# Two cross-attention layers on one core: where the side jobs, the doubling and the key sums are done

**Trace summary.** One profiled execution on the slowest core, in us unless ns is written; L12 is line 12 of the kernel. 1 busy time (PEld: TensorE's weight loads), 2 busy tenths in 40 slices (PEclk: granted clock), 3 DMA queues, 4 the chain that ended last, 5 costly groups with the idle time before them and its releaser, 6 DMA issues. The chain is left out here.

```text
span 2138.7 us, 27497 instructions
## 1 busy us (share of the span) xinstructions
PE 2089.7 (98%) x8514; PEld 1520.4 (71%) x8514; DVE 1638.7 (77%) x2584; ACT 1082.3 (51%) x3401; POOL 1417.7 (66%) x1062
## 2 busy tenths in 40 slices
PE   7999999999999999999999899999999999999999
PEld 7777677777777777777777468666666666665998
DVE  4889999999999999999997765556666665642577
ACT  3565555655665556555556328543434444332433
POOL 1477787778777878788777336287877878761221
PEclk9999999999999999999999999999999999999999
DMA  3000000000000000000001310011111111101110
GB/s 134 30 15 16 29 29 15 24 21 30 16 29 15 30 29 15 15 29 30 15 11 40 135 54 1 30 44 57 45 43 55 33 58 29 44 0 52 38 53 25
DMA packets 15140, 75.64 MB, mean 35 GB/s; under 512 B 1746, under 2 KB 2114, under 8 KB 13986
## 3 DMA queue, kind: packets, MB, share of 16 engines
q1 hardware_dynamic: 14994, 73.89, 10.5%
HBM read 72.97 MB, written 0.92 MB: 35 GB/s over the span
## 5 line engine op out<-in xcount | busy, mean ns | idle before, releaser
L539 ACT ACTIVATE l_prod_act<-l_prod_act 125x128 f32<-125x128 f32 x1152 | 343.8, 301 | 353.0 <-DVE l_prod_act L714 353.0
L634 POOL TENSOR_TENSOR l_prod<-l_prod 125x256 f32<-125x256 f32 x480 | 350.4, 737 | 239.6 <-DVE l_prod L714 239.4
L971 POOL TENSOR_TENSOR l_acc<-l_acc,l_probs 125x896 f32<-125x896 f32 x160 | 346.3, 2164 | 81.4 <-ACT l_probs L918 65.9
L714 DVE TENSOR_TENSOR l_prod<-l_side,xq 125x512 f32<-125x512 f32 x480 | 325.6, 678 | 45.1 <-PE l_side L823 38.7
L993 DVE TENSOR_TENSOR l_scaled<-l_slots,rk 125x896 f32<-125x896 f32 x192 | 207.0, 1084 | 198.8 <-PE l_slots L1060 198.7
L918 ACT ACTIVATE l_probs<-l_scaled 125x896 f32<-125x896 f32 x192 | 183.1, 954 | 318.7 <-DVE l_scaled L993 293.5
L628 POOL TENSOR_TENSOR l_acc<-l_acc,l_probs 125x896 f32<-125x896 f32 x160 | 339.2, 2120 | 0.0
L557 ACT ACTIVATE l_probs<-l_slots,mask_bias 125x448 f32<-125x448 f32 x384 | 225.5, 624 | 59.7 <-PE l_slots L775 54.1
L684 DVE SCALAR_TENSOR_TENSOR top<-l_side,mask_bias,top 125x448 f32<-125x448 f32 x330 | 217.1, 666 | 8.0 <-PE l_side L806 8.0
L539 ACT ACTIVATION_READ_ACCUMULATOR l_prod_act<-l_prod_act 125x1 f32 x1152 | 219.1, 190 | 0.0
L723 DVE TENSOR_REDUCE l_msq<-l_prod 125x4 f32<-125x256 f32 x480 | 197.3, 412 | 22.3 <-POOL l_prod L634 22.3
(11 more groups left out here) (261 smaller groups left out, 4619.4 us busy)
## 6 DMA issues: line engine op xcount, KB each, us to landing
land<-in_ctxT SPq DMA_DIRECT2D x32, 750.0 KB, 4.2
l_nat<-in_ctxN SPq DMA_DIRECT2D x16, 750.0 KB
post_we<-in_experts SPq DMA_DIRECT2D x20, 384.0 KB, 3.0
spare<-in_ctxN SPq DMA_DIRECT2D x8, 750.0 KB
nat<-in_ctxN SPq DMA_DIRECT2D x8, 750.0 KB
spare<-in_wo SPq DMA_DIRECT2D x2, 2048.0 KB, 9.0
spare<-in_wqT SPq DMA_DIRECT2D x4, 512.0 KB, 8.8
mid_fac<-in_factors SPq DMA_DIRECT2D x1, 2048.0 KB, 7.6
```

Of the source, the lines that this page charges most:

```text
L539: last = act.activation(whole, whole, ACT.Copy, accum_out=msq[:, t, 4 * g + c:4 * g + c + 1])
L634: pool.tensor_tensor(buf[:, :, 0:C // 2], buf[:, :, 0:C // 2], buf[:, :, C // 2:C], ALU.add).then_inc(s.half_sum, 1)
L714: dve.tensor_tensor(to[:, :, :], bank, xt.unsqueeze(1).to_broadcast([KT, 4, C]), ALU.mult).then_inc(s.side_dve, 1)
L971: pool.tensor_tensor(acc[:, :], acc[:, :], P[t % NP][:, :], ALU.add).then_inc(s.acc, 1)
```

**Timings so far.**

| | before |
|---|---|
| median of 3 runs | 2141.82 us (2140.28 to 2142.17) |
| profiled execution | 2140.49 us, its span 2138.7 us |
| granted TensorE clock | 0.996 of full speed, the 2.4 GHz level |
| busy share of the span: TensorE, VectorE, ScalarE, GpSimd | 98%, 77%, 51%, 66% |
| an exponential's half tile (L557, ScalarE) | 624 ns |
| GpSimd's addition to `acc` in the first layer (L628) | 2120 ns |
| GpSimd's halving of an N job (L634) | 737 ns |
| VectorE's product of an N or A job (L714) | 678, 685 ns |
| VectorE's reduction of an N job (L723) | 412 ns |
| VectorE's largest scores of an M job (L684) | 666 ns |
| VectorE's reciprocal of half the sums in the second layer (L1006) | 2927 ns |
| ScalarE's adding up of an A job (L539), four copies | from 644.82 to 646.02 us |

**Reference program.**

```python
x = x + cross_attention_0(layernorm(x), ctx, mask)      # softmax(q k^T / sqrt(128)) v, 16 heads, 8 key heads
x = x + ffn_0(layernorm(x))                             # eight factors, summed
x = x + cross_attention_1(layernorm(x), ctx)            # q and k each divided by their root mean square, with gains
x = x + mixture_of_experts(layernorm(x))                # 16 experts, top 4, and a shared one
```

**Change tried.** In the first layer every tile now has two N and two A jobs (before: two or three N, and the rest A), and `STEPS` spreads all side jobs over the twelve steps. The doubling `xq = 2 nat - high` moves from one VectorE instruction at a batch's first step to GpSimd, in four parts of two passes each, during steps 5 to 8 of the batch before, into a second buffer. ScalarE's second copy of the sums, the norms and the rounded copy of the context move to other places in its order; the reciprocals and GpSimd's normalising move as well. In the second layer `acc` is split into a rounded high and low part (ScalarE, VectorE), TensorE sums the two in rounded matmuls instead of one unrounded one per half, one tile later, and the values are copied out by halves.

```diff
...
 NPROD, NPROD_ACT, LAG_N, NLOW = 4, 2, 3, 4
-BLOCKS_N = [(t, g) for t in range(NT) for g in range(3 - t % 2)]
-BLOCKS_A = [(t, g) for t in range(NT) for g in range(3 - t % 2, NG)]
+BLOCKS_N = [(t, g) for t in range(NT) for g in range(2)]
+BLOCKS_A = [(t, g) for t in range(NT) for g in range(2, NG)]
 NBLK, NBLK_A = len(BLOCKS_N), len(BLOCKS_A)
 Job = namedtuple("Job", "kind b i")
-STEPS = ["NMNMM", "MNAMNMAN", "NMANMNAM", "MNAMNMAN", "NMANMNAM", "MNAMNMA", "NAMNMAN", "MANMNA", "MANMNAN", "TANTNAN", "NNN", ""]
+STEPS = ["MNMAMNMA", "MNMAMNMA", "NMAMNMA", "NMANMA", "NMANMA", "NMANMA", "NMANMA", "NMAMNMA", "MNMANA", "NATTNA", "NANA", "NANA"]
+INVERTED = [0] * 3 + [1] * 8 + [0]
+NXQ = 4
 JOBS, STEP_JOBS = [], {}
...
                     act.wait_ge(s.scores, 2 * NT * (b - 1))
-                    act.wait_ge(s.side_pe, last_of(b - 2, "NA") + 1)
+                    act.wait_ge(s.side_pe, (job_at("A", b - 2, 5) if part == 0 else last_of(b - 2, "NA")) + 1)
                 cols = slice(0, S // NLOW) if part == 0 else slice(S // NLOW, S)
...
                 act.wait_ge((s.ld_nat0, s.ld_nat1)[b % 2], 16 * ((b + 1) // 2))
-                act.wait_ge(s.side_dve, number(last_of(b - 1, "NA"), "MTNA"))
-                act.activation(xq[:, :, :].bitcast(F32R), nat[b % 2][:, :, :], ACT.Copy).then_inc(s.nat_hi, 1)
+                if b >= 2:
+                    act.wait_ge(s.side_dve, number(last_of(b - 2, "NA"), "MTNA"))
+                act.activation(xq[b % 2][:, :, :].bitcast(F32R), nat[b % 2][:, :, :], ACT.Copy).then_inc(s.nat_hi, 1)
             def add_up(n):
...
                 act.wait_ge(s.den, 2 * b + half + 1)
-                need(act, s.o_done, 2 * b)
+                need(act, s.o_done, 2 * b - 1 + half)
                 act.activation(den[:, half, :], bank_of("D", 0, half)[:, 0:HALF], ACT.Copy).then_inc(s.den_out, 1)
...
                 for t in range(NT):
-                    if t == 1 and b > 0:
-                        sums_out(b - 1, 1)
                     for tile in tile_ahead(1, b, t):
...
                         sums_out(b - 1, 0)
+                        norms_out(b - 1)
+                    if t == 2 and b + 1 < B:
+                        nat_high(b + 1)
                     if t == NT - 1:
-                        if b + 1 < B:
-                            nat_high(b + 1)
                         if b + 2 < B:
...
                             add_up(n)
+                        if n == first_of(b, "A") and b > 0:
+                            sums_out(b - 1, 1)
                         if JOBS[n].kind == "V":
...
                 values_out(b)
-                norms_out(b)
                 if b + 2 < B:
                     context_high(b + 2, 1)
+            norms_out(B - 1)
             for half in range(2):
...
                 pool.tensor_tensor(o, o, den[:, half, :], ALU.mult).then_inc(s.o_done, 1)
+            def twice_less_high(b, part):
+
+                need(pool, s.nat_hi, b)
+                tiles = slice(NT // NXQ * part, NT // NXQ * (part + 1))
+                to, x = xq[b % 2][:, tiles, :].bitcast(F32), nat[b % 2][:, tiles, :]
+                pool.tensor_tensor(to, x, to, ALU.subtract).then_inc(s.xq, 1)
+                pool.wait_ge(s.xq, 2 * (NXQ * b + part) + 1)
+                pool.tensor_tensor(to, to, x, ALU.add).then_inc(s.xq, 1)
+
             def make_shift(b):
...
                                    ALU.mult).then_inc(s.shift, 1)
+            for part in range(NXQ):
+                twice_less_high(0, part)
             for b in range(B):
...
                         add(b, t)
-                    if b > 0 and t in (7, 11):
-                        normalise(b - 1, t // 11)
+                    if 5 <= t < 5 + NXQ and b + 1 < B:
+                        twice_less_high(b + 1, t - 5)
+                    if t == 0 and b > 1:
+                        normalise(b - 2, 1)
+                    if t == NT - 1 and b > 0:
+                        normalise(b - 1, 0)
                     if b + 1 < B:
...
                             halve(n)
+            normalise(B - 2, 1)
             for half in range(2):
...
                 dve.tensor_reduce(negmax[:, 4 * i:4 * i + 4], bank, AX.X, ALU.max, negate=True).then_inc(s.side_dve, 1)
-            def twice_less_high(b):
-
-                need(dve, s.nat_hi, b)
-                dve.scalar_tensor_tensor(xq[:, :, :].bitcast(F32), nat[b % 2][:, :, :], 2.0, xq[:, :, :].bitcast(F32),
-                                         ALU.mult, ALU.subtract).then_inc(s.xq, 1)
-
             def multiply(n):
...
                 if n == first_of(b, "N"):
-                    dve.wait_ge(s.xq, b + 1)
+                    dve.wait_ge(s.xq, 2 * NXQ * (b + 1))
                 if kind == "N":
...
                 bank = side[n % 3][0:KT, :].rearrange("p (h c) -> p h c", c=C)
-                xt = xq[:, t, :].bitcast(F32)
+                xt = xq[b % 2][:, t, :].bitcast(F32)
                 dve.tensor_tensor(to[:, :, :], bank, xt.unsqueeze(1).to_broadcast([KT, 4, C]),
...
                         add_up(JOBS[n].b, JOBS[n].i - LAG_N)
-            twice_less_high(0)
             for b in range(B):
+                inverted = 0
                 for t in range(NT):
-                    jobs = STEP_JOBS[b, t]
-                    if t == 0 and b > 0:
-                        twice_less_high(b)
-                    for at, n in enumerate(jobs):
+                    for at, n in enumerate(STEP_JOBS[b, t]):
                         side_job(n)
-                        if at == 3 and b > 0 and 2 <= t < 2 + QBLK:
-                            invert(b - 1, t - 2)
-                    if b == B - 1 and 2 <= t < 2 + QBLK and len(jobs) < 4:
-                        invert(b - 1, t - 2)
+                        if at < INVERTED[t] and b > 0:
+                            invert(b - 1, inverted)
+                            inverted += 1
                     if t == NT - 1:
...
                 act.activation(P[t % NP][:, :], scaled[t % 2][:, :], ACT.Exp).then_inc(s.probs, 1)
+            def sum_high(b):
+
+                act.wait_ge(s.acc, (NT - 1) * (b + 1))
+                need(act, s.den, b)
+                act.activation(acc_hi[:, :], acc[:, :], ACT.Copy).then_inc(s.acc_hi, 1)
+
             def values_out(b):
+                dst = m.qs[:, b, :, :].rearrange("p (a h) q -> p a (h q)", a=2)
+                act.wait_ge(s.pv_first, b + 1)
+                act.activation(dst[:, 0, :], psO[:, 0, 0:HALF], ACT.Copy).then_inc(s.o_raw, 1)
                 act.wait_ge(s.pv, NT * b + NT)
-                dst = m.qs[:, bass.ds(b, 1), :, :].rearrange("p o (a h) q -> p (o a) (h q)", a=2)
-                act.activation(dst, psO[:, :, 0:HALF], ACT.Copy).then_inc(s.o_raw, 1)
+                act.activation(dst[:, 1, :], psO[:, 1, 0:HALF], ACT.Copy).then_inc(s.o_raw, 1)
             def body(b, par, nxt, nxt2):
...
                 values_out(b)
+                sum_high(b)
             def keep_fold(i):
...
                 if t == 1:
-                    need(pool, s.den, b)
+                    need(pool, s.acc_lo, b)
                     pool.tensor_tensor(acc[:, :], P[0][:, :], P[1][:, :], ALU.add).then_inc(s.acc, 1)
...
                                   qhi[par][:, :].bitcast(F32), ALU.subtract).then_inc(s.q_lo, 1)
+            def sum_low(b):
+
+                dve.wait_ge(s.acc_hi, b + 2)
+                need(dve, s.den, b)
+                dve.tensor_tensor(acc_lo[:, :], acc[:, :], acc_hi[:, :].bitcast(F32), ALU.subtract).then_inc(s.acc_lo, 1)
+
             def invert(b):
...
             def normalise(b):
-                dve.wait_ge(s.o_raw, b + 1)
+                dve.wait_ge(s.o_raw, 2 * b + 2)
                 o = m.qs[:, bass.ds(b, 1), :, :].rearrange("p o (a h) q -> p (o a) (h q)", a=2)
...
                     if t == 0 and not start:
+                        sum_low(b - 1)
+                    if t == 1 and not start:
                         invert(b - 1)
-                    if t == 1 and not start:
+                    if t == 2 and not start:
                         normalise(b - 1)
...
             batches(dve, body)
+            sum_low(B - 1)
             invert(B - 1)
...
                         need(pe, (s.ld_nat0, s.ld_nat1)[par], 8 * (b + par))
-                        need(pe, s.o_raw, b)
+                        need(pe, s.o_raw, 2 * b - 1 if b > 0 else 0)
                         if b == 0:
...
                             pe.wait_ge(s.fold_dve, 2)
+                elif t == 0:
+                    need(pe, s.o_raw, 2 * b)
                 cols = slice(HALF * half, HALF * half + HALF)
...
                     last.then_inc(s.pv, 1)
+                elif t == NT - 1:
+                    last.then_inc(s.pv_first, 1)
             def sums(b):
-                pe.wait_ge(s.acc, (NT - 1) * (b + 1))
+                pe.wait_ge(s.acc_lo, b + 1)
                 need(pe, s.inv, 2 * b)
...
                 for half in range(2):
```

(22 more changed lines are left out.)

**Estimate beforehand.** TensorE was taken to bound both attention layers, in the first with VectorE 94% busy beside it. 2141.8 - 21 (first layer) + 3 (start) - 11 (second layer) = 2113 us, range 2098 to 2130.

**Outcome.** Run time went down by 1.6%.

The changed kernel takes 2108.21 us (2108.02 to 2109.3) against 2141.99: ratio 0.9844, 95% interval 0.9827 to 0.9861, 33.8 us faster. Its profiled span is 2106.3 us.

The account below looks back on a forecast made before the run.

Parts of the forecast that it names:

- the largest term: First layer: 1.5 of 2.1 us of TensorE stalls a batch come back, 14 x 1.5 = 21 us less.
- Where the stalls were: First layer: about 2.1 us a batch, at VectorE's 4.42 us doubling, GpSimd's last sum and in short waits during gapless VectorE work.
- room down to 68.0 us: First layer: TensorE's matmuls estimated at 68.0 us a batch, against batches lasting 70.1 us.
- Why they were there: First layer: VectorE, busy 94%, holds TensorE up; the change takes some 7 us of 70 from VectorE and levels the jobs.
- The size of the first layer's gain: First layer: 1.5 of 2.1 us a batch expected back over 14 batches, 21 us.
- The start: First layer's start: the first doubling takes about 8 us on GpSimd instead of 1.8 on VectorE; 3 us lost.
- The second layer: Second layer, TensorE 100% busy: rounded matmuls for the sums save 16 x 0.68 = 11 us.
- 0.68 us a batch: Second layer's sums: four rounded matmuls take 0.82 us of TensorE instead of 1.50 for two unrounded ones.
- the second wait: Second layer: the two reciprocals (2 x 2.9 us) still delay a scaling by a few tenths.
- the rounded parts would be ready in time: Second layer: the new copy and subtraction, about 1 us each, should end near when the sums, one tile later, want them.
- 87% forecast: First layer: GpSimd's busy share rises from 80% to about 87%, with eight half passes added and six halvings removed.
- fall behind: Strongest way to slower: GpSimd late in steps 4 to 8, 2 us lost a batch, about 2155 us; slower overall 0.05.

**Why the prediction was right in its time, and wrong in its parts.**

The time was right (2113 forecast, 2108.2 measured, a gain of 29 against 33.8 us), but partly by luck: the first layer gained 13 us more than forecast, the second layer 7 less, and the start lost 2 more, and the reason given for the largest term was wrong.

**The main cause** is a part that the forecast had no price for: the moved reciprocals and the moved normalising of GpSimd. Alone in the kernel before they gave 27.3 us (2114.35 us) of the 33.8. The second layer's part alone gave 4.2 (2137.43). Together that is 31.5 us; everything else in the change nets to about 2. (The kernels below give 8.2 us for the job lists and the doubling's move together, less 5.3 lost at the start.)

**Where the stalls were: right.** The forecast said that TensorE lost about 2.1 us a batch to waits at the first layer's batch boundary, behind VectorE's 4.42 us doubling and GpSimd's last sum, and had room down to 68.0 us. Batches fell from 69.84 to 67.59 us, a little under that estimate, and the boundary's waits of 0.71 and 0.96 us went (one of 0.19 is left).

**Why they were there: wrong.** The failed step is that the gain comes from taking some 7 us of 70 off VectorE: VectorE's 94% busy share was taken for the limit. With only the reciprocals and the normalising moved VectorE is still busy 94.3 us of 100, and TensorE 99.87. What counted most was when the doubling ended. Of its 4.42 us, 1.61 were work (it took 1.76 us in the first batch, begun with GpSimd idle) and 2.8 were waiting for GpSimd; in the kernel before, a 1.15 us normalising got in ahead of it at 13 of the 15 boundaries. With the reciprocals and the normalising moved it took 2.95 us, and ended 1.61 us behind GpSimd's instruction as before. The page "SBUF — State Buffer" of the Trainium skill, section "SBUF: two separate sides", says that VectorE with two SBUF inputs and a GpSimd instruction that reads SBUF take a shared port pair as an exclusive lock for a whole instruction; the traces agree, with 1.61 us between the two ends in both kernels.

The kernel before shows the price by itself. At its first boundary no normalising stands behind the addition, as there is no batch to normalise yet; at the second there is one. The first matmuls of two successive steps, the doubling and GpSimd, at the first boundary and then at the second:

```profile
142.58 0.71 PE L772 MATMUL l_slots<-l_qhi,l_clo 128*125 128x448 f32 x1
148.90 0.71 PE L772 MATMUL l_slots<-l_qhi,l_clo 128*125 128x448 f32 x1
143.67 2.95 DVE L697 SCALAR_TENSOR_TENSOR xq<-l_nat,xq 125x1536 f32<-125x1536 f32 x1 [0.29 <-ACT xq L529]
142.88 2.13 POOL L628 TENSOR_TENSOR l_acc<-l_acc,l_probs 125x896 f32<-125x896 f32 x1
144.96 2.51 POOL L610 TENSOR_TENSOR clo<-land,chi 128x375 fp32r<-128x375 f32 x1
...
211.62 0.71 PE L772 MATMUL l_slots<-qhi,clo 128*125 128x448 f32 x1
219.36 0.72 PE L772 MATMUL l_slots<-qhi,clo 128*125 128x448 f32 x1
212.85 4.42 DVE L697 SCALAR_TENSOR_TENSOR xq<-spare,xq 125x1536 f32<-125x1536 f32 x1
212.42 2.15 POOL L628 TENSOR_TENSOR l_acc<-l_acc,l_probs 125x896 f32<-125x896 f32 x1
214.50 1.16 POOL L641 TENSOR_TENSOR qs<-qs,l_den 128x448 f32<-128x448 f32 x1
```

The step took 148.90-142.58 = 6.32 us with the doubling at 2.95, and 219.36-211.62 = 7.74 us with the doubling at 4.42. With the reciprocals and the normalising moved it took 6.3 to 6.4 us at every boundary but the last. That is 1.4 of the 2.0 us that a middle batch gained by the two moves (70.1 to 68.1); the other 0.6 are in the second and third steps behind it (6.3 and 6.6 us became 6.1 and 6.2).

**What the doubling and the lists are worth depends on each other.** Four kernels with the rest of the change in place:

| | doubling on GpSimd | doubling on VectorE, one block |
|---|---|---|
| old lists | 2114.5 us | 2116.4 us |
| new lists | 2108.2 us | 2154.5 us |

The old lists have three jobs and none in the last two steps, where VectorE catches up and the doubling hides; the new ones have four in each, and the block stops TensorE for about 2 us, after which the granted clock reads 0.61 and 0.54 for two stretches of 2 us. That the empty steps are what hides the doubling is read from the lists and not tested alone. The 1.9 us in the upper row lie within the intervals of the two runs. So lists and doubling belong together and give 8.2 us, not the 21 of the forecast.

**The size of the first layer's gain: too low.** "1.5 of the 2.1 us" a batch back, 21 us in all, measured 15 x 2.25 = 33.7 us: TensorE's idle time there is gone.

**The start: right in kind, 3 us forecast, 5.3 measured.** With only the first batch's doubling put back on VectorE that batch ended at 145.0 us instead of 150.3. TensorE waited 3.17 us for the first product, which had waited for the doubling, and then the clock fell, which the forecast had left out. The changed kernel's lines (busy times of the engines, the clock third from the end):

```profile
80.00:84.00 4.00, 0.83 (x3) 0.11 (x2) 0.85 (x2) 0.79 (x2) 3.84 (x5) 1.00 0.19 78
84.00:86.00 2.00, 1.87 (x4) 1.23 (x5) 1.88 (x4) 0.94 (x7) 0.75 (x2) 0.57 0.00 0
86.00:88.00 2.00, 2.00 (x6) 1.18 (x5) 0.82 (x2) 0.34 (x3) 1.49 (x2) 0.58 0.00 0
```

**The second layer: 11 us forecast, 4.2 measured.** The term "0.68 us a batch" is right for the matmuls (1.50 to 0.82 us), but a batch fell only from 34.14 to 33.88. TensorE's sums used to cover ScalarE's copy of the values; moved one step on, they leave the next values waiting for the copy's second half (from one boundary to the next step 3.01 us instead of 2.73), and the two reciprocals hold up a scaling by 0.54 instead of 0.35 us (3.27 and 3.08 us instead of 2.73). 0.68 less 0.28 less 0.19 is 0.21, near the 0.26 measured. The forecast had the second wait as a constant and the first not at all. With the sums made a step earlier and GpSimd kept out of their way a batch took 33.67 us. That the rounded parts would be ready in time was right: TensorE waited for them once in the 16 batches, 0.3 us. Only GpSimd's first addition of a batch waits for the low part (2.75 us at the boundary at 1484 us; in the kernel before it waited 2.07 us for the sums).

**GpSimd: right.** 87% forecast, 86.6 measured, and it did not fall behind.

**Still open:** how the 27.3 us split between the reciprocals and the normalising, which were moved in one run. The price of a normalising that gets in ahead of the doubling is shown, 1.4 us a batch, but not which of the two moves changed that order: a normalising still stands behind the same addition, and it is not shown why GpSimd went first before and VectorE after. Nor was the doubling moved to GpSimd with the reciprocals and the normalising left in place. That takes away the same wait, so it might have given much of the 27.3 us by itself; what is shown is that the two moves give them without it.

**What to carry to other kernels.**

A busy share (here 94%) doesn't show that an engine is the limit: look at what stands in its queue at the place where the bottleneck waits, and how much of that instruction's time is itself a wait. VectorE's time for an operation on two SBUF tensors depends on what GpSimd does at that moment, so which of the two engines goes first behind a long GpSimd instruction can be worth more than moving VectorE's work away: here small moves in the orders of GpSimd and VectorE gave 27 of 34 us. When matmuls are shortened, ask what they covered.

**What was not expected of the hardware.**

The same VectorE doubling of 125x1536 took 1.76, 2.79, 2.95, 3.34, 4.42 or, once, 5.52 us, and a quarter of it 1.88 or 2.45 us, by GpSimd's instructions around it; behind the last GpSimd instruction that it waited for, 1.61 us were left, and 0.42 of a quarter. The 5.52 us, with two normalisings ahead of it, stood in a batch of 70.2 us among batches of 68.1. A 125x896 subtraction took 1.09 us with GpSimd idle and, with the second layer's sums made one step earlier, 2.22 under a 3.42 us GpSimd instruction. The wait goes both ways: GpSimd's 1.00 us low part took 2.51 us behind the doubling.

Two idle stretches of TensorE, 1.86 us with the doubling in one block on VectorE under the new lists and 3.17 us at the changed kernel's start, were each followed by about 4 us at a granted clock of 0.54 to 0.61, so mostly at the 1.2 GHz level. The page "TensorE: Matmul & The Clock Gate" of the Trainium skill, section "What's actually happening", has the array's clock passed through a gate at half rate or in full by recent activity; the trace agrees, as behind the first of these stretches two 512-column matmuls started 0.43 us apart (721.56 and 721.99) instead of 0.23.
